# Two transformer blocks on one chip: modulation and projection weights laid out by part, the first norm's transposes ahead of its scale products, and a zero fill shared with ScalarE

## The chip, the cores and the metric

The kernel runs on the 8 cores of one Trainium2 chip. Each core takes one of the 8 batch elements (a 256 x 256 float32 array x) and runs the same program with its own copy of all weights; the cores do not speak to each other. The metric is the device time of one execution in microseconds (us), set by the slowest core. Each core has five engines that run their own instruction streams and wait for each other through semaphores: TensorE (PE, matrix products, its weight loads are shown as PEld), VectorE (DVE), ScalarE (ACT), GpSimd (POOL) and SyncE (SP, which here only issues DMAs).

## The reference

Two blocks of the same plan, with different attention and feed-forward parts. Each block gets six modulation vectors from a condition vector c of 256 numbers per batch element:

```python
mod = (silu(c) @ wmod).reshape(8, 6, 1, 256)       # wmod is 256 x 1536
sa, ca, ga, sb, cb, gb = (mod[:, i] for i in range(6))
ga = sign(ga) * max(abs(ga), 0.25)                 # gb likewise; sign(0) is +1
h = layernorm(x) * (1 + ca) + sa
x = x + ga * attention(h)
h = layernorm(x) * (1 + cb) + sb
x = x + gb * feed_forward(h)
```

Layer 0: 16 heads of width 16 with rotary positions on half of each head, softmax without a mask, then a mixture of 16 experts (176 wide, the six of highest score per token, weighted by their softmax score). Layer 1: differential attention (16 query heads, 4 key/value heads, two softmaxes per head, a causal mask, a group norm over tokens), then a gated feed-forward part of 1024. All inputs and the output are float32.

## The kernel before

**Parts of the program.** Every engine's program is written out by hand, in the order in which the engine is to work; nothing is moved by a scheduler. The parts come in the same order on all engines: first norm and modulation of layer 0, projection to q, k and v, attention, second norm and router, mixture of experts, then the same for layer 1.

**The first microseconds.** TensorE runs 14 matrix products on a tile of zeros (`keep_clock`, L107) to have its clock up. DVE clears that tile, then clears the halves of `k_pad` that no key fills (`v.memset`, L1775, two instructions of 64 partitions x 2048), then takes the mean and variance of x (`norm_vector`, L236 and L240). ScalarE issues the loads of x and of the first constants, applies Silu to the condition vectors (L1669, `cond_silu`), loads a second table of functions (L1670) and makes 1/sqrt(var + eps) with Ln and Exp (L254, L257). DVE then writes the normalised x (`ln_xn`, L245).

**From the modulation to h.** `modulation_tensor` (L153) multiplies 128 x 128 blocks of the modulation weights with `cond_silu`: four products for the shift, which wait for the first piece of `wmod` (`columns_in`), and four for the scale, which wait for the second (`scale_in`). `modulation_vector` (L163, L164) copies both from PSUM and adds 1 to the scale; the semaphore behind it is `mod_ready`. `norm_tensor` (L265) turns the normalised x round, so that features lie along partitions. ScalarE (L272) and DVE (L279) each write one half of h = scale * x + shift; both wait for `mod_ready` and for the transposes. `qkv_tensor_project` (L308) needs both halves.

**The DMA queue.** SP issues layer 0's loads in this order: the condition vectors, the shift part of `wmod`, the scale part, the q and k weights, the v weights, the other four parts of `wmod`, the output projection `wo`, the remaining constants and small inputs, and then tiles of the expert weights (`w_raw`, 128 x 768, L746). A piece of a matrix of 256 rows lies in SBUF as two halves of 128 rows beside each other, `[P, KD, n]` with KD = 2; in DRAM the two halves are as wide as the whole matrix, so a piece of it is two separate runs per partition:

```python
sp.dma_start(c.wmod[:, :, 0:D], args.wmod[0][:, :, 0:D]).then_inc(mo0a.columns_in, 16)
```

**GpSimd.** It clears the stacks for q and k first, then, once layer 0's q and k are done (`q0.q_lo`), splits each raw weight tile into a high part (`w_hi`, L756) and the rest (`w_lo`, L762): six tiles ahead (`EARLY_SPLITS`), and a conversion of a table (`which`) between the third and the fourth. Then it multiplies `wo` with the gate (`gate_weights`, L495).

**The end of attention.** While GpSimd splits, DVE runs the 16 maxima of the score rows and then the gate of layer 0 in four steps (`gate_vector`). The last step (L206) reads two tiles in SBUF and writes `gate0a`. Behind it on DVE stand the scalings of the attention output (L709). TensorE multiplies the scaled output with the gated `wo`, and DVE adds the result to x (`add_vector`, L474), from which the second norm goes on.

Of the kernel before, what the change touches and what calls it, by code (L numbers as in the profile page):

```python
# [69 lines left out]
A_MOD, A_GATE, B_MOD, B_GATE = 0, 2 * D, 3 * D, 5 * D  # L70
# [227 lines left out]
def qkv_tensor_project(pe, c, q):  # L298
# [3 lines left out]
    for n, (t, bank, at, lo, hi, done) in enumerate(q.products):  # L302
# [1156 lines left out]
def program(nc, args):  # L1459
    with ExitStack() as stack:  # L1460
# [125 lines left out]
        def _(sp):  # L1586
            sp.dma_start(c.cond[:], args.cond).then_inc(cond_in, 16)
            sp.dma_start(c.wmod[:, :, 0:D], args.wmod[0][:, :, 0:D]).then_inc(mo0a.columns_in, 16)
            sp.dma_start(c.wmod[:, :, D:2 * D], args.wmod[0][:, :, D:2 * D]).then_inc(mo0a.scale_in, 16)
            w_qkv0 = args.w_attn[0][:, 0:KD * QKV].rearrange("p (k n) -> p k n", k=KD)  # L1590
            sp.dma_start(c.w_qkv[:, :, 0:512], w_qkv0[:, :, 0:512]).then_inc(q0.w_in, 16)
            sp.dma_start(c.w_qkv[:, :, 512:QKV], w_qkv0[:, :, 512:QKV]).then_inc(q0.wv_in, 16)
            sp.dma_start(c.wmod[:, :, 2 * D:], args.wmod[0][:, :, 2 * D:]).then_inc(mo0b.columns_in, 16)
# [342 lines left out]
```

## Time and profile before

| | us |
|---|---|
| median of 3 runs | 188.83 (188.40 to 189.12) |
| the profiled execution | 189.47 |
| its span, slowest core (core 4) | 187.4 |
| spans of its eight cores | 185.5 to 187.4 |

| engine, core 4 | busy us | share of the span |
|---|---|---|
| PE | 173.5 | 93% |
| PEld | 137.9 | 74% |
| DVE | 119.7 | 64% |
| ACT | 106.5 | 57% |
| POOL | 93.6 | 50% |

The span runs from a core's first instruction to its last; the execution's time is a little longer than the longest span. The profile shows one execution. Busy shares are means over stages that are bound by different things: from about 56 us on, the expert products keep TensorE full, whereas in the first 12 us it is filled with products on zeros while it waits for loads. What ends a wait is read from the chain of waits and from the timelines.

### The profile page before, as it was taken

How to read it: one execution, taken by the hardware profiler on the slowest of the kernel's cores; microseconds unless marked ns; L12 is line 12 of the kernel's file. 1: busy time of each engine (PE TensorE's matmuls, PEld its weight loads, DVE VectorE, ACT ScalarE, POOL GpSimd, SP SyncE). 2: the span in 40 equal slices, each digit the busy share in tenths (PEclk: the TensorE clock that was granted, in tenths of full speed). 3: DMA queues.
4: the chain of work that ended last, by engine and by line, in shares of the span. 5: the costliest groups of instructions: out<-in, count | busy, mean ns of one | idle time of the engine just before them, and what ended most of it. 6: DMA issues, size and time to landing. Idle time of an engine off the chain costs nothing.

```text
span 187.4 us, 3902 instructions; the slowest of 8 cores (185.5 to 187.4 us)
## 1 busy us (share of the span) xinstructions
PE 173.5 (93%) x1376; PEld 137.9 (74%) x1381; DVE 119.7 (64%) x308; ACT 106.5 (57%) x232; POOL 93.6 (50%) x97
## 2 busy tenths in 40 slices
PE   7898999879899999999999999798999888999992
PEld 2455896546599999999998887665565555789982
DVE  5528896774767666555555789698663566645543
ACT  4327968674358666666666329915667873154340
POOL 8821599981008888888885046482365730000000
PEclk9999999999999999999999999999999999999999
DMA  4999444350001799999997100000000000000001
GB/s 97 242 302 296 172 122 131 87 169 1 0 0 41 183 268 244 245 256 263 227 299 230 57 0 0 3 0 2 1 7 1 4 2 0 3 0 0 3 0 56
DMA packets 9458, 18.82 MB, mean 100 GB/s; under 512 B 1440, under 2 KB 4288, under 8 KB 9440
## 3 DMA queue, kind: packets, MB, share of 16 engines
q1 hardware_dynamic: 9152, 18.24, 34.4%
q10 hardware_dynamic: 288, 0.34, 0.7%
q8 instruction: 11, 0.18, 0.4%
q14 instruction: 7, 0.06, 0.1%
HBM read 18.28 MB, written 0.26 MB: 99 GB/s over the span
## 4 chain that ended last, share of the span: by engine, by line
PE 71%; DVE 10%; ACT 7%; issue 5%; DMA 5%; SPq 1%; POOL 1%; DVEq 0%; ACTq 0%; POOLq 0%
PE ps L822 22%; PE ps L863 10%; PE ps L1174 5%; DMA wmod<-in_wmod 4%; PE ps L153 3%; PE ps L107 3%; PE ps L308 3%; PE ps L1163 2%; PE ps L608 2%; PE ps L549 2%; PE ps L1124 2%; PE ps L595 2%; PE ps L1207 2%; PE ps L434 2%; PE ps L852 1%
## 5 line engine op out<-in xcount | busy, mean ns | idle before, releaser
L762 POOL TENSOR_TENSOR w_lo<-w_raw,w_hi 128x768 fp32r<-128x768 f32 x30 | 55.4, 1853 | 32.0 <-ACT w_hi L754 23.7
L822 PE MATMUL ps<-q_rows,w_hi 128*128 128x256 f32 x240 | 44.5, 284 | 0.0
L822 PEld LDWEIGHTS ps<-q_rows,w_hi 128*128 128x128 f32 x240 | 37.4, 192 | 0.4 <-issue 0.4
L822 PE MATMUL ps<-q_rows,w_lo 128*128 128x256 f32 x120 | 33.7, 283 | 0.0
L863 PE MATMUL ps<-w_hi,q_rows 128*128 128x256 f32 x120 | 26.2, 285 | 0.5 <-DVE q_rows L907 0.5
L754 ACT ACTIVATE w_hi<-w_raw 128x768 fp32r<-128x768 f32 x24 | 20.1, 845 | 9.3 <-PE ps L863 8.8
L822 PEld LDWEIGHTS ps<-q_rows,w_lo 128*128 128x128 f32 x120 | 23.0, 192 | 0.0
L863 PEld LDWEIGHTS ps<-w_hi,q_rows 128*128 128x128 f32 x120 | 20.7, 191 | 0.9 <-DVE q_rows L907 0.9
L899 DVE TENSOR_TENSOR ps<-probs,ps 128x256 f32<-128x256 f32 x22 | 9.4, 429 | 17.9 <-PE ps L852 17.9
L1436 POOL TENSOR_SCALAR_AFFINE_SELECT probs<-probs 128x256 f32<-128x256 f32 (+1 forms) x24 | 11.7, 492 | 13.3 <-ACT probs L1277 13.2
L875 ACT ACTIVATE probs<-ps 128x256 f32<-128x256 f32 x30 | 11.5, 384 | 11.7 <-PE ps L822 11.7
L894 DVE TENSOR_TENSOR probs<-probs,ps 128x256 f32<-128x256 f32 x30 | 12.6, 419 | 7.9 <-ACT probs L875 6.3
L107 PE MATMUL ps<-warm 128*128 128x512 bf16 x48 | 16.1, 440 | 1.4 <-DVE warm L1771 1.3
L1277 ACT ACTIVATE probs<-ps 128x512 f32<-128x512 f32 x24 | 13.7, 584 | 6.1 <-PE ps L1163 5.4
L863 PE MATMUL ps<-w_lo,q_rows 128*128 128x256 f32 x60 | 17.0, 283 | 0.0
L695 DVE TENSOR_REDUCE maxima<-ps 128x2 f32<-128x512 f32 x16 | 10.5, 688 | 2.3 <-PE ps L549 2.2
L1329 DVE TENSOR_REDUCE unit_maxima<-ps 128x2 f32<-128x512 f32 x16 | 10.4, 685 | 1.9 <-PE ps L1126 1.5
L863 PEld LDWEIGHTS ps<-w_lo,q_rows 128*128 128x128 f32 x60 | 11.5, 191 | 0.0
L308 PE MATMUL ps<-w_attn,h 128*128 128x256 f32 (+2 forms) x48 | 10.9, 383 | 0.3 <-DVE h L279 0.3
L665 ACT ACTIVATE probs<-ps 128x512 f32<-128x512 f32 x16 | 9.0, 591 | 3.3 <-PE ps L583 3.2
L308 PEld LDWEIGHTS ps<-w_attn,h 128*128 128x128 f32 x48 | 7.9, 190 | 3.6 <-issue 1.9
L107 PEld LDWEIGHTS ps<-warm 128*128 128x128 bf16 x53 | 5.8, 113 | 6.1 <-issue 3.2
(179 smaller groups left out, 352.0 us busy)
## 6 DMA issues: line engine op xcount, KB each, us to landing
w_raw<-in_w_tiles SPq DMA_DIRECT2D x30, 384.0 KB, 4.9
wmod<-in_wmod SPq DMA_DIRECT2D x8, 256.0 KB, 5.6
w_attn<-in_w_attn SPq DMA_DIRECT2D x4, 320.0 KB, 6.0
w_attn<-in_w_attn SPq DMA_DIRECT2D x2, 512.0 KB, 10.0
wmod<-in_wmod SPq DMA_DIRECT2D x1, 1024.0 KB, 10.8
x_tokens<-in_x ACTq DMA_DIRECT2D x1, 256.0 KB, 3.6
w_attn<-in_w_attn SPq DMA_DIRECT2D x1, 256.0 KB, 8.3
q_rows<-max_rows SPq DMA_DIRECT2D x16, 2.0 KB
```

The source lines that it names most:

```text
L107: pe.matmul(c.ps[:, bank, :], c.warm[:, 0:P], c.warm[:, :], start=True, stop=True)
L308: mm = pe.matmul(c.ps[:, bank, at:at + hi - lo], c.h[:, k, t * P:(t + 1) * P], c.w_qkv[:, k, lo:hi], start=(k == 0), stop=(k == KD - 1))
L695: v.tensor_reduce(c.maxima[h // PER_GROUP][:, :, h:h + 1], ps[:, row0_bank(h), :].rearrange("p (q k) -> p q k", q=BT), AX.X, ALU.max).then ...
L754: eng.activation(w.hi[t % W_SLOTS][:], w.raw[:, t % RAW_SLOTS, :], ACT.Copy).then_inc(w.hi_done, 1)
L762: g.tensor_tensor(w.lo[t % W_SLOTS][:], w.raw[:, t % RAW_SLOTS, :], w.hi[t % W_SLOTS][:].bitcast(F32), ALU.subtract)\
L822: mm = pe.matmul(c.ps[:, up_bank(n), part * T:(part + 1) * T], a[:, at:at + P], b[:, k, :], start=(first and e == 0), stop=(last and e == ...
L863: mm = pe.matmul(c.ps[:, y_bank(t), 0:D], a[:, n % 2, t * P:(t + 1) * P], b[:, 2 * KD * P:], start=(n == m.first and e == 0), stop=(n == m ...
L875: a.activation(c.silu[:, n % 2, :], c.ps[:, up_bank(n), 0:T], ACT.Silu).then_inc(m.sems.silu_done, 1)
L894: v.tensor_tensor(c.act[:, n % 2, :], c.silu[:, n % 2, :], c.ps[:, up_bank(n), T:2 * T], ALU.mult)\
L1277: a.activation(c.probs[:, m % PROB_SLOTS, :], ps[:, key_bank(m), :], ACT.Exp, scale=SCALE).then_inc(o.exp_done, 1)
L1329: v.tensor_reduce(o.maxima[p][:, 1, i:4:2], by_half(bank), AX.X, ALU.max).then_inc(o.max_done, 1)
L1436: g_.affine_select(out=at, in_=at, compare_op=ALU.is_ge, fill=0.0, base=0, pattern=[[0, count], [1, P]], channel_multiplier=-1).then_inc(o ...
```

## The change

- `wmod` gets the shape `[P, 6, KD, D]`, in SBUF and in DRAM (`by_part`): the six parts one after the other, each with its two halves beside each other. The q, k, v weights are kept as two blocks, q and k (512 columns) and v (256). Every piece that SP loads is then one run per partition: 2 KB instead of 2 x 1 KB for a part of `wmod` and for v, 4 KB instead of 2 x 2 KB for q and k, 8 KB instead of 2 x 4 KB for the last four parts of `wmod`. Layer 1's six pieces of `wmod` change likewise. The bytes are the same.
- The load of the condition vectors goes from the head of SP's queue to ScalarE's, between x and the first constants.
- On TensorE `norm_tensor` goes between the shift and the scale products; the two zero products between these are gone, and three stand ahead of the projection instead of two.
- DVE clears one half of `k_pad`; the other half is written by ScalarE in four copies of zeros (64 partitions x 512), between its Exp and its half of h. TensorE waits for five fills instead of two.

```diff
@@ program
-        c.wmod = sb("wmod", [P, KD, 6 * D], F32)
+        c.wmod = sb("wmod", [P, PARTS, KD, D], F32)
-        c.w_qkv = w_attn[:, 0:KD * QKV].rearrange("p (k n) -> p k n", k=KD)
+        c.w_qkv = [w_attn[:, KD * lo:KD * hi].rearrange("p (k n) -> p k n", k=KD) for lo, hi in ((0, BANK), (BANK, QKV))]
@@ sync
-            sp.dma_start(c.cond[:], args.cond).then_inc(cond_in, 16)
-            sp.dma_start(c.wmod[:, :, 0:D], args.wmod[0][:, :, 0:D]).then_inc(mo0a.columns_in, 16)
-            sp.dma_start(c.wmod[:, :, D:2 * D], args.wmod[0][:, :, D:2 * D]).then_inc(mo0a.scale_in, 16)
...
+            sp.dma_start(c.wmod[:, 0, :, :], args.wmod[0][:, 0, :, :]).then_inc(mo0a.columns_in, 16)
+            sp.dma_start(c.wmod[:, 1, :, :], args.wmod[0][:, 1, :, :]).then_inc(mo0a.scale_in, 16)
+            sp.dma_start(w_attn[:, 0:KD * BANK], args.w_attn[0][:, 0:KD * BANK]).then_inc(q0.w_in, 16)
+            sp.dma_start(w_attn[:, KD * BANK:KD * QKV], args.w_attn[0][:, KD * BANK:KD * QKV]).then_inc(q0.wv_in, 16)
+            sp.dma_start(c.wmod[:, 2:, :, :], args.wmod[0][:, 2:, :, :]).then_inc(mo0b.columns_in, 16)
@@ tensor
             modulation_tensor(pe, c, mo0a, 0, KD)
-            keep_clock(pe, c, 7, 2)
-            modulation_tensor(pe, c, mo0a, KD, 2 * KD)
             pe.wait_ge(consts_in, 16)
             norm_tensor(pe, c, norm0a)
-            keep_clock(pe, c, 7, 2)
+            modulation_tensor(pe, c, mo0a, KD, 2 * KD)
+            keep_clock(pe, c, 7, 3)
             qkv_tensor_project(pe, c, q0)
             qkv_tensor_turn(pe, c, q0, 0, 6)
-            pe.wait_ge(pads_set, 2)
+            pe.wait_ge(pads_set, 5)
@@ scalar
             a.dma_start(c.x[:], args.x).then_inc(x_in, 16)
+            a.dma_start(c.cond[:], args.cond).then_inc(cond_in, 16)
...
             norm_scalar_rstd(a, c, norm0a)
+            a.wait_ge(warm_set, 1)
+            for piece in range(4):
+                a.activation(c.k_pad[1][0:64, 2 * piece:2 * piece + 2, :],
+                             c.warm[0:64, :].rearrange("p (j n) -> p j n", j=2), ACT.Copy).then_inc(pads_set, 1)
             norm_scalar(a, c, norm0a)
@@ vector
-            for half in range(2):
-                other = slice(64 * (1 - half), 64 * (1 - half) + 64)
-                v.memset(c.k_pad[half][other, :, :].bitcast(F32), 0.0).then_inc(pads_set, 1)
+            v.memset(c.k_pad[0][64:P, :, :].bitcast(F32), 0.0).then_inc(pads_set, 1)
@@ kernel
+    def by_part(m):
+        return halves(m).reshape(128, 2, 6, 256).transpose(0, 2, 1, 3)
```

TensorE's program from its start to the projection (L308), before the change; the first L153 row is the shift, the second the scale, and L265 is the transposes:

```order
L107 MATMUL ps<-warm 128x512 x14
L153 MATMUL ps<-cond_silu,wmod 128x64 x4
L107 MATMUL ps<-warm 128x512 x2
L153 MATMUL ps<-cond_silu,wmod 128x64 x4
L265 MATMUL ps<-consts_t,ln_xn 128x128 x4
L107 MATMUL ps<-warm 128x512 x2
L308 MATMUL ps<-w_attn,h 128x512 x4
```

The same stretch of TensorE's program after it:

```order
L107 MATMUL ps<-warm 128x512 x14
L153 MATMUL ps<-cond_silu,wmod 128x64 x4
L265 MATMUL ps<-consts_t,ln_xn 128x128 x4
L153 MATMUL ps<-cond_silu,wmod 128x64 x4
L107 MATMUL ps<-warm 128x512 x3
L308 MATMUL ps<-w_attn,h 128x512 x4
```

The transposes went ahead of the scale products, and of the four products on zeros between the shift and the projection three are left.

ScalarE's program from its start to its half of h (L272), before the change; DMA rows are issues on ScalarE's own queue:

```order
L1666 DMA x_tokens<-in_x 128x512
L1667 DMA consts_t<-in_consts 128x160
L1669 ACT_TABLE_LOAD
L1669 ACTIVATE cond_silu<-cond 128x4
L1670 ACT_TABLE_LOAD
L254 ACTIVATE ln_log_var<-ln_moments,eps 128x1 x2
L257 ACTIVATE ln_rstd<-ln_log_var 128x1 x2
L272 ACTIVATE h<-ps,shift0a,scale0a 128x256
```

The same stretch of ScalarE's program after it:

```order
L1664 DMA x_tokens<-in_x 128x512
L1665 DMA cond<-in_cond 128x4
L1666 DMA consts_t<-in_consts 128x160
L1668 ACT_TABLE_LOAD
L1668 ACTIVATE cond_silu<-cond 128x4
L1669 ACT_TABLE_LOAD
L254 ACTIVATE ln_log_var<-ln_moments,eps 128x1 x2
L257 ACTIVATE ln_rstd<-ln_log_var 128x1 x2
L1674 ACTIVATE k_pad<-warm 64x512 x4
L272 ACTIVATE h<-ps,shift0a,scale0a 128x256
```

One DMA issue and four copies of zeros came in, both ahead of ScalarE's half of h.

SP's queue from its start to the output projection's weights, before the change (a shape 128x2x256 is two runs of 256 float32 per partition):

```order
L1587 DMA cond<-in_cond 128x4
L1588 DMA wmod<-in_wmod 128x2x256
L1589 DMA wmod<-in_wmod 128x2x256
L1591 DMA w_attn<-in_w_attn 128x2x512
L1592 DMA w_attn<-in_w_attn 128x2x256
L1593 DMA wmod<-in_wmod 128x2x1024
L1594 DMA w_attn<-in_w_attn 128x1024
```

The same stretch of SP's queue after it:

```order
L1588 DMA wmod<-in_wmod 128x512
L1589 DMA wmod<-in_wmod 128x512
L1590 DMA w_attn<-in_w_attn 128x1024
L1591 DMA w_attn<-in_w_attn 128x512
L1592 DMA wmod<-in_wmod 128x2048
L1593 DMA w_attn<-in_w_attn 128x1024
```

The load of cond left SP's queue, and the five loads behind it are one run per partition.

## Rows read from the trace of the kernel before

**Rows 1.** Cores: span from first to last instruction, mean granted TensorE clock.

```profile
core 3: 186.5 us, clock 0.998
core 4: 187.4 us, clock 0.999
```

**Rows 2.** Timeline, core 4: start us, us, engine, line, what [idle before <- releaser].

```profile
10.75 0.54 DVE L279 TENSOR_SCALAR h<-ps,scale0a,shift0a 128x256 f32<-128x256 f32 x1 [0.30 <-PE ps L265]
20.86 0.83 POOL L756 CAST w_hi<-w_raw 128x768 fp32r<-128x768 f32 x1 [2.90 <-DMA w_raw<-in_w_tiles]
...
37.62 1.83 POOL L762 TENSOR_TENSOR w_lo<-w_raw,w_hi 128x768 fp32r<-128x768 f32 x1
37.99 1.74 DVE L206 SCALAR_TENSOR_TENSOR gate0a<-gate_sign,gate_size 128x256 f32<-128x256 f32 x1
...
46.58 0.85 DVE L474 TENSOR_TENSOR x_tokens<-x_tokens,ps 128x256 f32<-128x256 f32 x2 [0.79 <-PE ps L608]
```

**Rows 3.** Timeline, core 3, the same instructions.

```profile
10.63 0.54 DVE L279 TENSOR_SCALAR h<-ps,scale0a,shift0a 128x256 f32<-128x256 f32 x1 [0.30 <-PE ps L265]
19.12 0.84 POOL L756 CAST w_hi<-w_raw 128x768 fp32r<-128x768 f32 x1 [0.97 <-DMA w_raw<-in_w_tiles]
...
35.86 1.83 POOL L762 TENSOR_TENSOR w_lo<-w_raw,w_hi 128x768 fp32r<-128x768 f32 x1
37.90 0.42 DVE L206 SCALAR_TENSOR_TENSOR gate0a<-gate_sign,gate_size 128x256 f32<-128x256 f32 x1
...
45.52 0.85 DVE L474 TENSOR_TENSOR x_tokens<-x_tokens,ps 128x256 f32<-128x256 f32 x2 [0.79 <-PE ps L608]
```

**Rows 4.** Chain of waits, core 4: start us, us, what.

```profile
2.00 6.97 DMA wmod<-in_wmod
...
9.11 1.07 PE ps L153 x8
10.19 0.46 PE ps L265 x4
```

**Rows 5.** Timeline, core 4, first 11 us (ACTq and SPq are queues that issue DMAs).

```profile
0.80 0.41 ACTq L1666 DMA_DIRECT2D x_tokens<-in_x  x1
0.80 0.39 SPq L1587 DMA_DIRECT2D cond<-in_cond  x1
...
1.25 5.62 PE L107 MATMUL ps<-warm 128*128 128x512 bf16 x14 [1.25 <-DVE warm L1771]
1.26 0.70 SPq L1588 DMA_DIRECT2D wmod<-in_wmod  x1
...
3.92 0.20 ACT L1669 ACTIVATE cond_silu<-cond 128x4 f32<-128x4 f32 x1 [0.92 <-DMA cond<-in_cond]
3.95 1.76 DVE L1775 MEMSET k_pad<- 64x2048 f32 x1 [0.48 <-issue]
4.14 1.28 ACT L1670 ACT_TABLE_LOAD   x1
...
6.89 0.33 ACT L257 ACTIVATE ln_rstd<-ln_log_var 128x1 f32<-128x1 f32 x2
...
7.11 0.74 DVE L245 TENSOR_SCALAR ln_xn<-x_tokens,ln_moments,ln_rstd 128x256 f32<-128x256 f32 x2 [0.46 <-ACT ln_rstd L257]
...
10.30 0.15 DVE L164 TENSOR_SCALAR scale0a<-ps 128x2 f32<-128x2 f32 x1
```

**Rows 6.** DMA issues, core 4: queue, count, KB each, us from issue to landing.

```profile
x_tokens<-in_x ACTq DMA_DIRECT2D x1, 256.0 KB, 3.6
```

**Rows 7.** Groups by form, ScalarE, core 4: count | busy us, mean ns | idle before.

```profile
L445 ACT ACTIVATE k_pad<-ps 64x512 fp32r<-64x512 f32 x10 | 5.9, 593 | 0.4 <-PE ps L434 0.2
```

**Rows 8.** Stretches, core 4: busy us of PE, PEld, DVE, ACT, POOL; PEclk, DMA share, GB/s.

```profile
4.00:6.50 2.50, 2.50 (x8) 0.86 (x6) 2.44 (x5) 1.41 (x2) 2.44 (x5) 1.00 0.65 143
7.00:9.00 2.00, 1.51 (x10) 1.04 (x10) 0.74 (x2) 0.22 (x2) 1.31 (x5) 1.00 0.99 271
18.00:20.00 2.00, 1.99 (x19) 1.75 (x18) 1.50 (x4) 1.95 (x5) 0.00 (x0) 1.00 0.98 360
```

More of the change, by code:

```diff
@@ L69 @@
 MASKED = -1e30
-A_MOD, A_GATE, B_MOD, B_GATE = 0, 2 * D, 3 * D, 5 * D
+A_MOD, A_GATE, B_MOD, B_GATE, PARTS = 0, 2, 3, 5, 6
 C_ID = 0
@@ L123, in modulation_parts @@
         mo.sems, mo.i, mo.layer, mo.part = shared, i, i // 2, "ab"[i % 2]
-        mo.base = (A_MOD, B_MOD)[i % 2]
-        mo.gate_base = (A_GATE, B_GATE)[i % 2]
+        mo.part_of = (A_MOD, B_MOD)[i % 2]
+        mo.gate_part = (A_GATE, B_GATE)[i % 2]
         mo.gate_bank = (7, 6, 3, 3)[i]
@@ L153, in modulation_tensor @@
             mm = pe.matmul(c.ps[:, mo.columns_bank, mo.columns_at + COLS * j:mo.columns_at + COLS * (j + 1)],
-                           c.wmod[:, k, mo.base + j * P:mo.base + (j + 1) * P],
+                           c.wmod[:, mo.part_of + j // KD, k, (j % KD) * P:(j % KD + 1) * P],
                            c.cond_silu[:, mo.layer, k:k + 1].to_broadcast([P, COLS]), start=(k == 0), stop=(k == KD - 1))
@@ L173, in gate_tensor @@
         mm = pe.matmul(c.ps[:, mo.gate_bank, 0:D], c.cond_wide[:, mo.layer, k, :],
-                       c.wmod[:, k, mo.gate_base:mo.gate_base + D], start=(k == 0), stop=(k == KD - 1))
+                       c.wmod[:, mo.gate_part, k, :], start=(k == 0), stop=(k == KD - 1))
     if last == KD:
@@ L307, in qkv_tensor_project @@
         for k in range(KD):
-            mm = pe.matmul(c.ps[:, bank, at:at + hi - lo], c.h[:, k, t * P:(t + 1) * P], c.w_qkv[:, k, lo:hi],
+            mm = pe.matmul(c.ps[:, bank, at:at + hi - lo], c.h[:, k, t * P:(t + 1) * P],
+                           c.w_qkv[lo // BANK][:, k, lo % BANK:lo % BANK + hi - lo],
                            start=(k == 0), stop=(k == KD - 1))
@@ L1608, in _ @@
                 if t in BESIDE[:6]:
-                    piece = slice(D * BESIDE.index(t), D * BESIDE.index(t) + D)
-                    sp.dma_start(c.wmod[:, :, piece], args.wmod[1][:, :, piece])\
+                    part = BESIDE.index(t)
+                    sp.dma_start(c.wmod[:, part, :, :], args.wmod[1][:, part, :, :])\
                         .then_inc(mo1a.columns_in if t in BESIDE[:2] else mo1b.columns_in, 16)
@@ L1903, in attention_weights @@
     def attention_weights(qkv, wo):
-        return _np.concatenate([halves(qkv).reshape(128, -1), halves(wo).reshape(128, -1)], axis=1)
+        return _np.concatenate([halves(m).reshape(128, -1) for m in (qkv[:, 0:512], qkv[:, 512:768], wo)], axis=1)
+    def by_part(m):
+        return halves(m).reshape(128, 2, 6, 256).transpose(0, 2, 1, 3)
     consts, which = constants()
@@ L1910 @@
                                for core in range(CORES)])
-    args.wmod = [give("wmod0", halves(a["L0_wmod"])), give("wmod1", halves(a["L1_wmod"]))]
+    args.wmod = [give("wmod0", by_part(a["L0_wmod"])), give("wmod1", by_part(a["L1_wmod"]))]
     wo0 = _np.zeros((16, 32, 256), _np.float32)
```

4 lines of the change are left out of this document (removed).

## The prediction

> **What bounds the kernel now.** I read the spans of the cores first, then the timelines of the slowest core (4) and of one that is 0.9 us shorter (3), then the chain of waits back to the first microsecond, then the DMA share by stretch. From the moment at which attention's result is added to x (DVE, L474) the rest takes the same time on both cores: 187.4 - 46.58 = 140.8 us on core 4 and 186.5 - 45.52 = 141.0 us on core 3 [rows 1 to 3]. The other six repeat it. So the change is worth what it moves L474, one for one.
>
> Two chains lead to L474. **The pace**: from the first norm's output h (L279), through projection, scores and softmax. On core 3 it sets the end: 45.52 - 10.63 = 34.9 us [rows 3]. **The weight split**: GpSimd waits for the first raw weight tile, splits six tiles, and holds back the DVE instruction that makes gate0a (L206). On core 3 GpSimd's last w_lo ends at 37.69, before gate0a's start at 37.90, and gate0a takes 0.42 us. On core 4 w_lo runs until 37.62 + 1.83 = 39.45, gate0a starts at 37.99 and takes 1.74 us, ending 0.28 us after w_lo [rows 2, 3]. There L474 comes 46.58 - 20.86 = 25.7 us after the first split, and the split started after 2.90 us of waiting for its DMA [rows 2]. With h for the start of L279 and R for that of the first split:
>
> L474 = the later of h + 34.9 and R + 25.7.
>
> Core 4 gives 10.75 + 34.9 = 45.65 by pace and 20.86 + 25.7 = 46.56 by split: the DMA queue sets it. Core 3 gives 45.53 and 44.82: the pace sets it.
>
> The profiled execution took 189.47 us, 2.07 more than its span, and lies 0.64 above the median of 188.83.
>
> **The change part by part: h.** On core 4 the scale half of the modulation weights, issued at 2.00, landed at 8.97, and the products started at 9.11 (1.07 us); the transposes stood behind them (0.46) [rows 4], while mod_ready was done beside them (L164, 10.30 + 0.15 [rows 5]). With the transposes ahead, h starts after L164 and no longer after the transposes: 10.75 - 10.45 = 0.30 less about 0.05 of handover, a gain of 0.25. The two warm matmuls that stood between the products go and one is added behind: the transposes take their place.
>
> The landing moves too. The cond DMA leaves SP's queue: its issue from 0.80 to 1.19 and the gap to 1.26 put all of SP's DMAs 0.46 us earlier. Two runs per partition become one, and the issue of the first should go from 0.70 us to the 0.41 us that x, one run per partition, takes on ScalarE's queue [rows 5]. With a landing at 7.5 to 8.0 the next thing is late: the 14 warm matmuls end at 1.25 + 5.62 = 6.87 [rows 5]. Behind them: 1.07 for the shift products, 0.46 for the transposes, 1.07 for the scale products, 0.27 until the end of L164 (10.45 - 10.18 [rows 4, 5]). That is 9.74 at most, and 9.5 if the products run without gaps. I take h = 9.6, a gain of 1.15 on core 4. Were the landing as late as before, the gain would be 0.25.
>
> **ScalarE and DVE before h.** DVE drops one zero fill (1.76 us from 3.95), which until now the first statistics waited for; after it they wait for x, which lands 0.80 + 3.6 = 4.4 [rows 5, 6]. That does not bring h forward by itself: ScalarE's second table load becomes the late one. cond now stands behind x on ScalarE's queue, so I put it at 4.4 to 4.6 instead of 3.92 [rows 5]; 0.20 for Silu and 1.28 for the load give 6.1, and Ln and Exp (0.7) end near 6.9 instead of 7.22. Normalised x is then ready at 7.55 instead of 7.85, in time for the transposes at 7.94. The four zero fills cost ScalarE 4 x 0.593 = 2.37 us by the nearest row, a 64x512 copy [rows 7]: 6.9 + 2.4 = 9.3. h on ScalarE waits for mod_ready until about 9.5, so they hide, with 0.2 us to spare. If that cover goes, each further 0.1 us is paid in h.
>
> **R.** The first weight tile stands behind everything SP loads for layer 0. Its gain has three terms. The head start is 0.46. Idle: from 4.0 to 6.5 us the DMA engines were only 0.65 busy, at 143 GB/s, 0.35 x 2.5 = 0.88 us unused. Rate: with the engines full, the stretch 7 to 9, where 1 KB runs are common, moved 271 GB/s and 18 to 20, with the 3 KB runs of weight tiles, 360 [rows 8]. The shift, scale and value weights (768 KB, 786 kB, in 1 KB runs) cost 2.90 us at the one and 2.18 at the other: up to 0.72. So R gains from 0.46 (runs don't matter) to 2.06. Runs of 2 KB lie between the rows' sizes, so I take about half of the last two terms: 1.2 us. No trace of before has 8 KB runs, which the last 1 MB of modulation weights gets; I cost them at nothing between the ends, 271 and 360 GB/s on 1049 kB, which is 0.96 us wide.
>
> The Trainium skill (DMA: Bandwidth & Descriptors, Specifications) puts the smallest transfer for full line rate at 512 B. By that rule 1 KB and 2 KB runs move alike and only the head start is left. The trace does not agree: 271 against 360 GB/s at a share of 0.98 to 0.99 [rows 8].
>
> Nothing else should show. Layer 1's modulation pieces become one run each, but land beside a product stage that is bound by TensorE. The wait for five zero fills instead of two stands behind the projection and its transposes on TensorE, which start after h, and is met at 9.3.
>
> **Sum.** For the profiled execution: R = 20.86 - 1.2 = 19.66, L474 = 45.4; h = 9.6 gives 44.5. So 45.4 + 140.8 + 2.07 = 188.3, 1.2 less. Where the split is late by less, as at the median, 188.83 - 1.2 = 187.6. Below that the pace is a floor: 44.5 + 140.9 + 2.07 = 187.5. Between the two I predict 187.7 us.
>
> **Rivals.** First: **the layout gives nothing** and the stream gains the head start alone. For it: bytes are unchanged, and the idle of 4 to 6.5 us may be start-up that no layout fills. Against it: the two rates of rows 8. R gains 0.46 and h 0.25 to 0.7: 188.4 at the median. Chance 0.22. The skill's 512 B rule would give this one.
>
> Second: **the transfers gain all of it** (2.06) and the pace alone sets the end, at its best, with ScalarE's fills at 9.3 as the bound of h: 9.3 + 34.9 + 140.9 + 2.07 = 187.2. For it: 0.35 of the engines idle. Against it: some of that idle is latency. Chance 0.13.
>
> Third, on the other side: **ScalarE becomes the bound before h**, since cond, the table load and the four fills stand in one line there. For it: only 0.2 us of slack, and no row of before has a copy of that form (bfloat16 from SBUF). Against it: ScalarE copies of other forms keep near 0.6 us for 512 elements. It turns slower than before in this execution only from h = 46.58 - 34.9 = 11.7, that is from 1.2 us per fill; at 1.4 us per fill they end at 12.5, and the time is 12.5 + 34.9 + 140.9 + 2.07 = 190.4. Chance 0.05.
>
> **How the numbers follow.** The forecast has 0.60, with 187.3 to 188.2 as its own range. 0.5% is about what a measurement of this kernel can tell from no change: below 187.89 is faster, above 189.77 slower. Of the forecast's 0.60, 0.48 lies below 187.89, and with the second rival's 0.13 faster has 0.61; the rest of it, 0.12, with the first rival's 0.22 gives 0.34 for the same; the third gives 0.05 for slower. The range of 187.0 to 188.8 takes in the second rival below and the first above, with the spread of the runs (0.4 us) around them.
>
> **What would show it.** In the changed profile L474 should start near 44.5 to 45.4 on the slowest core and the rest stay at 140.8 to 141.0. h should start at 9.4 to 9.7, the four fills end before it, and the transposes lie between the two groups of modulation products. The first split should start by 19.7 on the latest core. The 4 to 6.5 us stretch should be clearly above 143 GB/s. The prediction is wrong if R stays above 20, if ScalarE's h is released by its own fills, or if a load of 8 KB runs holds back the first weight tile.

## The result and the profile after

The change made the kernel slower: 193.23 us (median of 4 runs, 193.07 to 193.58) against 188.98 (188.40 to 189.89) beside it, a ratio of 1.0231 with a 95% interval of 1.0208 to 1.0254. The profiled execution took 193.58 us, 1.78 over its longest span. Some executions of the kernel before and of the experiments, one each of e6 and e7 among them, took 203 to 210 us, with a granted clock of 0.82 to 0.90 on two or four cores; the ratios leave them out, the medians of e1 to e4 do not.

Spans and granted clocks (columns as in [rows 1]):

```profile
core 1: 186.4 us, clock 1.000
core 2: 186.1 us, clock 1.000
core 3: 191.8 us, clock 0.982
core 4: 190.7 us, clock 0.982
core 5: 186.2 us, clock 0.998
```

Three cores take 186.1 to 186.4 us, no more than a fast core of the kernel before; the slowest has lost 5.3 us against the same core in [rows 1]. The cores now differ from each other by 5.7 us, and the long ones have a lower clock. The timeline of core 3 answers to [rows 3] and [rows 5]:

```profile
6.72 0.75 DVE L236 BATCH_NORM_STATS2 ln_stats<-x_tokens 128x6 f32<-128x256 f32 x2 [3.25 <-DMA x_tokens<-in_x]
...
8.13 0.21 ACT L1668 ACTIVATE cond_silu<-cond 128x4 f32<-128x4 f32 x1 [4.65 <-DMA cond<-in_cond]
...
8.36 1.28 ACT L1669 ACT_TABLE_LOAD   x1
8.39 1.10 PE L153 MATMUL ps<-cond_silu,wmod 128*128 128x64 f32 x8 [1.02 <-ACT cond_silu L1668]
...
10.04 0.33 ACT L257 ACTIVATE ln_rstd<-ln_log_var 128x1 f32<-128x1 f32 x2
10.27 0.73 DVE L245 TENSOR_SCALAR ln_xn<-x_tokens,ln_moments,ln_rstd 128x256 f32<-128x256 f32 x2 [2.46 <-ACT ln_rstd L257]
10.28 2.18 ACT L1674 ACTIVATE k_pad<-warm 64x512 fp32r<-64x512 bf16 x4
...
12.12 1.11 PE L265 MATMUL ps<-consts_t,ln_xn 128*128 128x128 f32 x4 [2.62 <-DMA consts_t<-in_consts]
13.02 1.81 PE L153 MATMUL ps<-cond_silu,wmod 128*128 128x64 f32 x8
...
15.13 0.57 ACT L272 ACTIVATE h<-ps,shift0a,scale0a 128x256 f32<-128x256 f32 x1 [2.67 <-DVE scale0a L164]
15.13 0.54 DVE L279 TENSOR_SCALAR h<-ps,scale0a,shift0a 128x256 f32<-128x256 f32 x1
...
23.79 0.83 POOL L757 CAST w_hi<-w_raw 128x768 fp32r<-128x768 f32 x1 [5.38 <-DVE q_stack L408]
...
43.21 0.42 DVE L206 SCALAR_TENSOR_TENSOR gate0a<-gate_sign,gate_size 128x256 f32<-128x256 f32 x1
50.83 0.85 DVE L475 TENSOR_TENSOR x_tokens<-x_tokens,ps 128x256 f32<-128x256 f32 x2 [0.79 <-PE ps L609]
```

Read from the top. x lands at 6.6 and cond at 8.1, where [rows 5] had ScalarE's Silu at 3.92. ScalarE's line (Silu, table load, Ln, Exp) starts 4 us later for it. Normalised x is complete at 11.00, but the transposes wait until 12.12 for the first constants, which hold the identity. On five of the eight cores they start within 0.05 us of the constants' landing, so there they are the load that ends the wait; on the other three normalised x comes 0.2 to 0.5 us later still. Two groups of products on TensorE take nearly twice their time: the transposes 1.11 us instead of 0.61, and the scale products 1.81 instead of 1.07 [rows 4]. The 0.61 is from the timeline of core 4 before the change; the 0.46 of [rows 4] is only the part of the transposes that stood behind the products in the chain.

```profile
10.02 0.61 PE L265 MATMUL ps<-consts_t,ln_xn 128*128 128x128 f32 x4
```

h starts at 15.13 instead of 10.63 [rows 3]. The fills end at 12.46 and are not what h waits for. The weight split no longer waits for its DMA but for DVE's q_stack, and gate0a takes 0.42 us: after h it is the pace that sets the end.

Why the products are slow is seen in the windows (columns as in [rows 8]). Core 3 first, then core 2, one of the short ones:

```profile
4.00:6.50 2.50, 2.50 (x7) 0.90 (x6) 0.00 (x0) 0.00 (x0) 2.44 (x5) 1.00 0.84 213
9.50:10.50 1.00, 0.00 (x0) 0.00 (x0) 0.23 (x1) 0.99 (x6) 0.00 (x0) 1.00 0.88 262
...
10.00:11.00 1.00, 0.00 (x0) 0.00 (x0) 0.73 (x2) 1.00 (x5) 0.00 (x0) 0.80 0.97 338
...
10.50:17.50 7.00, 5.38 (x17) 3.65 (x18) 1.67 (x7) 2.52 (x5) 2.69 (x2) 0.51 0.99 319
18.00:20.00 2.00, 2.00 (x6) 0.91 (x5) 0.90 (x4) 0.39 (x1) 0.41 (x2) 1.00 0.89 344
```

```profile
9.50:10.50 1.00, 1.00 (x9) 0.63 (x8) 0.33 (x3) 0.66 (x3) 1.00 (x1) 1.00 1.06 295
10.50:17.50 7.00, 5.97 (x21) 3.29 (x20) 4.63 (x14) 3.47 (x8) 1.49 (x4) 1.00 0.97 307
```

On core 3 TensorE did nothing from 9.49 to 12.12, and from 10.5 to 17.5 the mean granted clock was 0.51, close to the lower level of 1.2 GHz; from 18 to 20 it was 1.00 again. On core 2 the engine was busy through the same stretch and the clock stayed at 2.4 GHz.

So core 3's time splits against the forecast's own pace (transposes at 7.94, h 9.6, L474 at 44.5, 187.5 us): transposes 12.12 - 7.94 = 4.18 late; from transposes to h 15.13 - 12.12 = 3.01 instead of 1.66, 1.35 more; from h to the addition to x (L475 now) 35.70 instead of 34.9, 0.80 more; the rest 140.97, as before; 0.29 less over the span. 187.5 + 4.18 + 1.35 + 0.80 - 0.29 is 193.5, and 193.58 was measured. The first term is late loads; the next two lie in, or begin in, the stretch of the low clock. What made the loads late was the question for the experiments.

### The profile page after: what moved, and what is told of

The parts are those of the page before. It is cut to its first block, busy times and chain, and to the rows that moved or that the text cites. A ratio compares the mean times of both kernels' runs of the same rounds, so it can differ in the third digit from the quotient of the medians.

```text
span 191.8 us, 3908 instructions; the slowest of 8 cores (186.1 to 191.8 us)
## 1 busy us (share of the span) xinstructions
PE 176.3 (92%) x1380; PEld 139.5 (73%) x1380; DVE 116.9 (61%) x307; ACT 108.7 (57%) x236; POOL 93.5 (49%) x97
## 4 chain that ended last, share of the span: by engine, by line
PE 72%; DVE 8%; ACT 7%; DMA 6%; issue 3%; POOL 1%; ACTq 0%; SPq 0%; DVEq 0%; POOLq 0%
PE ps L823 21%; PE ps L864 10%; DMA consts_t<-in_consts 5%; PE ps L1175 5%; PE ps L107 4%; PE ps L153 3%; PE ps L308 3%; PE ps L596 2%; PE ps L1164 2%; PE ps L609 2%; PE ps L584 2%; PE ps L550 2%; PE ps L1125 2%; PE ps L1208 2%; PE ps L265 2%
## 5 line engine op out<-in xcount | busy, mean ns | idle before, releaser
L823 PE MATMUL ps<-q_rows,w_hi 128*128 128x256 f32 x240 | 44.5, 284 | 0.0
L107 PE MATMUL ps<-warm 128*128 128x512 bf16 x52 | 18.5, 462 | 1.3 <-DVE warm L1774 1.3
L1437 POOL TENSOR_SCALAR_AFFINE_SELECT probs<-probs 128x256 f32<-128x256 f32 (+1 forms) x24 | 11.7, 490 | 13.4 <-ACT probs L1278 13.3
L876 ACT ACTIVATE probs<-ps 128x256 f32<-128x256 f32 x30 | 11.5, 384 | 11.7 <-PE ps L823 11.7
L696 DVE TENSOR_REDUCE maxima<-ps 128x2 f32<-128x512 f32 x16 | 10.5, 688 | 2.3 <-PE ps L550 2.2
L308 PE MATMUL ps<-w_attn,h 128*128 128x256 f32 (+2 forms) x48 | 11.6, 398 | 0.0
L1330 DVE TENSOR_REDUCE unit_maxima<-ps 128x2 f32<-128x512 f32 x16 | 10.4, 685 | 2.0 <-PE ps L1127 1.5
L308 PEld LDWEIGHTS ps<-w_attn,h 128*128 128x128 f32 x48 | 8.2, 199 | 3.9 <-issue 2.4
## 6 DMA issues: line engine op xcount, KB each, us to landing
w_attn<-in_w_attn SPq DMA_DIRECT2D x1, 256.0 KB, 10.5
```

Source lines behind the costliest of these rows:

```text
L107: pe.matmul(c.ps[:, bank, :], c.warm[:, 0:P], c.warm[:, :], start=True, stop=True)
L696: v.tensor_reduce(c.maxima[h // PER_GROUP][:, :, h:h + 1], ps[:, row0_bank(h), :].rearrange("p (q k) -> p q k", q=BT), AX.X, ALU.max).then ...
L823: mm = pe.matmul(c.ps[:, up_bank(n), part * T:(part + 1) * T], a[:, at:at + P], b[:, k, :], start=(first and e == 0), stop=(last and e == ...
L876: a.activation(c.silu[:, n % 2, :], c.ps[:, up_bank(n), 0:T], ACT.Silu).then_inc(m.sems.silu_done, 1)
L1330: v.tensor_reduce(o.maxima[p][:, 1, i:4:2], by_half(bank), AX.X, ALU.max).then_inc(o.max_done, 1)
L1437: g_.affine_select(out=at, in_=at, compare_op=ALU.is_ge, fill=0.0, base=0, pattern=[[0, count], [1, P]], channel_multiplier=-1).then_inc(o ...
```

## The experiments

Two theories. **Turns**: the loads of ScalarE's queue and of SP's queue are served by turns, run for run, so that a load lands together with what stands beside it on the other queue, however few bytes it has. **Bytes or layout**: longer runs, or more bytes outstanding on SP's queue, hold ScalarE's loads back. In the kernel after, every core shows pairs. The DMA views of the first two loads of SP's queue (L1588 shift, L1589 scale) and of ScalarE's (L1664 x, L1665 cond), core 3: how long the issue took (ns), when it began, and the time to landing (us).

```profile
L1588 SPq DMA_DIRECT2D wmod<-in_wmod x1: 389/389/389, 0.8 to 0.8; - x1
DMA to landing us min/median/max: 5.6/5.6/5.6
L1664 ACTq DMA_DIRECT2D x_tokens<-in_x x1: 408/408/408, 0.8 to 0.8; - x1
DMA to landing us min/median/max: 5.8/5.8/5.8
L1589 SPq DMA_DIRECT2D wmod<-in_wmod x1: 411/411/411, 1.3 to 1.3; - x1
DMA to landing us min/median/max: 6.7/6.7/6.7
L1665 ACTq DMA_DIRECT2D cond<-in_cond x1: 453/453/453, 1.2 to 1.2; - x1
DMA to landing us min/median/max: 6.9/6.9/6.9
```

x lands 0.2 us behind the shift weights, and cond, 2 KB in all, 0.2 us behind the 256 KB of the scale weights. The third pair is looser: on the eight cores the constants land 0.2 to 1.2 us behind the query and key weights. The table gives landings (issue plus time to landing, us, lowest and highest of eight cores of one execution, to 0.1) and the start of h for both kernels and the runs that follow; "qk" are the query and key weights, and a part issued as two loads (e10) counts as landed with the second.

| kernel | x | cond | constants | shift | scale | qk | h |
|---|---|---|---|---|---|---|---|
| before | 3.5–4.4 | 3.2–4.1 | 3.7–4.9 | 6.6–7.6 | 7.7–9.0 | 8.7–10.8 | 9.7–10.8 |
| after | 4.6–7.5 | 5.7–8.2 | 8.2–12.1 | 4.4–7.3 | 5.5–8.0 | 8.0–10.8 | 10.4–15.1 |
| e1 cond back | 3.5–4.2 | 3.3–3.9 | 5.8–7.6 | 5.6–7.4 | 7.3–8.1 | 8.8–9.8 | 9.1–10.2 |
| e2 cond's move alone | 3.4–4.1 | 4.6–5.8 | 6.9–8.9 | 4.5–5.6 | 6.7–9.1 | 9.2–11.1 | 8.8–10.9 |
| e3 layout alone | 3.5–4.2 | 3.1–4.0 | 5.3–7.6 | 5.1–7.4 | 7.3–8.1 | 8.9–9.7 | 9.1–10.5 |
| e4 all but the layout | 3.8–4.6 | 4.5–5.7 | 6.9–8.9 | 4.4–5.6 | 6.9–9.1 | 8.8–10.8 | 9.3–10.7 |
| e5 order and fills alone | 3.5–4.4 | 3.2–4.2 | 3.7–4.6 | 6.5–7.1 | 7.7–8.8 | 9.3–10.6 | 9.6–10.3 |
| e7 cond last | 4.4–7.3 | 8.6–11.3 | 6.1–8.5 | 4.2–7.1 | 5.9–8.3 | 8.3–10.4 | 14.3–17.0 |
| e9 cond first | 6.7–8.4 | 3.7–4.4 | 9.0–10.4 | 3.6–4.2 | 6.4–8.2 | 8.8–10.2 | 11.2–13.6 |
| e10 halves | 4.1–5.2 | 4.9–6.3 | 6.6–7.1 | 4.7–6.0 | 7.3–8.1 | 9.4–10.2 | 9.4–10.8 |
| e8 constants on SP | 3.4–4.3 | 3.0–3.4 | 6.9–8.8 | 4.7–6.8 | 6.6–7.8 | 8.8–10.1 | 9.2–10.6 |

### e1: the change with cond left where it was

The kernel after with cond's load taken from ScalarE's queue and put back at the head of SP's.

```diff
+            sp.dma_start(c.cond[:], args.cond).then_inc(cond_in, 16)
-            a.dma_start(c.cond[:], args.cond).then_inc(cond_in, 16)
```

> The changed kernel with the load of cond back at the head of SP's queue; ScalarE's queue then holds x and the first constants, as before the change. Theory of turns (the two queues take turns run by run on the DMA engines, so that the n-th load of ScalarE's queue lands with the n-th load of SP's): x goes beside cond's 16-byte runs and lands at 3.5 to 4.5 us instead of 4.6 to 7.5, the constants go beside the shift weights and land at 5 to 6.5 instead of 8.2 to 12.1; ScalarE's first norm is done by 7.2, TensorE's clock does not fall, h starts at 9.4 to 9.8 on all cores, and the time is 187.3 to 188.2 us. Rival (long runs: the new layout alone crowds ScalarE's queue out, wherever cond stands): x still lands after 6 us on the slow cores, and the time stays above 191 us.

Measured: 188.34 us, ratio 0.9972 [0.9957, 0.9988]. One line undone takes back the whole loss. cond lands beside x at 3.3 to 4.2 and everything behind it follows; core 3 again:

```profile
3.41 0.20 ACT L1668 ACTIVATE cond_silu<-cond 128x4 f32<-128x4 f32 x1 [0.41 <-DMA cond<-in_cond]
3.89 0.75 DVE L236 BATCH_NORM_STATS2 ln_stats<-x_tokens 128x6 f32<-128x256 f32 x2 [0.42 <-DMA x_tokens<-in_x]
5.31 0.33 ACT L257 ACTIVATE ln_rstd<-ln_log_var 128x1 f32<-128x1 f32 x2
5.55 2.17 ACT L1674 ACTIVATE k_pad<-warm 64x512 fp32r<-64x512 bf16 x4
7.54 1.08 PE L153 MATMUL ps<-cond_silu,wmod 128*128 128x64 f32 x8 [1.63 <-DMA wmod<-in_wmod]
8.45 0.61 PE L265 MATMUL ps<-consts_t,ln_xn 128*128 128x128 f32 x4
...
10.20 0.55 DVE L279 TENSOR_SCALAR h<-ps,scale0a,shift0a 128x256 f32<-128x256 f32 x1
```

The shift weights are now what TensorE waits for, and no core's mean clock is under 0.996.

### e2, e3, e4, e5: which parts it takes

e2 is the kernel before with only cond's load moved to ScalarE's queue; e3 the kernel before with only the layout by part; e4 the kernel after without the layout; e5 the kernel before with only the order on TensorE and the split fill. Each diff is the piece of the change that is applied, or for e4 taken back, at its first lines.

```diff
e2, on before:
-            sp.dma_start(c.cond[:], args.cond).then_inc(cond_in, 16)
+            a.dma_start(c.cond[:], args.cond).then_inc(cond_in, 16)
```

> The kernel before with one edit: cond's load goes to ScalarE's queue, between x and the first constants. Theory of turns: a 256 KB part of the modulation weights is 256 runs of 1 KB here, twice as many turns of half the length, so x lands with the first half of the shift weights (about 5 us), cond with their second half (about 6.5) and the constants with the first half of the scale weights (about 7.5); the second table load ends at 8, normalised x is ready near 9.5, and since the transposes stand behind the scale products in this order, h starts at 10.5 to 11: 188.5 to 190 us. Rival (long runs): nothing of the layout is changed, x lands at 3.5 to 4.5 and cond right behind it: 188.3 to 188.8. Rival (the move alone does all of the harm): cond at 8 as in the changed kernel, 192 us or more.

```diff
e3, on before:
-        c.wmod = sb("wmod", [P, KD, 6 * D], F32)
+        c.wmod = sb("wmod", [P, PARTS, KD, D], F32)
...
```

> The kernel before with the layout by part alone: cond stays at the head of SP's queue, the order on TensorE and the zero fills on DVE are as before. Theory of turns: x lands at 3.5 to 4.5, the constants with the shift weights at 5 to 6.5; the scale weights land at 6 to 8 instead of 7.7 to 9.0, the first split on GpSimd is no longer held by its DMA; normalised x is ready at 7.85 as before (DVE's two fills end at 5.7), transposes behind the scale products: h at 9.7 to 10.2 on the slowest core, 187.8 to 188.5 us. Rival (long runs): x after 6 us on the slow cores, over 190 us.

```diff
e4, on after:
-        c.wmod = sb("wmod", [P, PARTS, KD, D], F32)
+        c.wmod = sb("wmod", [P, KD, 6 * D], F32)
...
```

> The changed kernel without the layout (two runs per partition as before): cond on ScalarE's queue, transposes ahead of the scale products, four fills on ScalarE. Theory of turns: the landings of the run with cond's move alone (cond about 6.5 us, constants about 7.5), and the fills now stand behind a rstd that is ready at 8.8 only: they end at 11, so ScalarE's half of h starts at 11: 189 to 190.5 us, TensorE's clock falling on the latest cores at most. Rival (long runs): everything as forecast for the changed kernel but the DMA gain, 188.0 to 188.6. Rival (the move alone): 192 us or more.

```diff
e5, on before:
-            modulation_tensor(pe, c, mo0a, KD, 2 * KD)
             pe.wait_ge(consts_in, 16)
             norm_tensor(pe, c, norm0a)
+            modulation_tensor(pe, c, mo0a, KD, 2 * KD)
...
+            a.wait_ge(warm_set, 1)
+            for piece in range(4):
...
```

> The kernel before with the transposes ahead of the scale products and the four zero fills on ScalarE; layout and cond as before. Theory of turns: the first landings are those of before (x 3.6 to 4.4 us, scale weights 7.7 to 9.0), rstd is ready at 5.5, the fills end by 8, h starts 0.2 to 0.3 earlier than before on each core, and the first weight split still waits for its DMA, so the time stays within 0.3 us of before: 188.4 to 188.9. Rival (these two edits cost part of the loss): above 189.5.

| kernel | us | ratio to before |
|---|---|---|
| e2 cond's move alone | 188.92 | 1.0005 [0.9979, 1.0031] |
| e3 layout alone | 188.61 | 0.9988 [0.9974, 1.0001] |
| e4 all but the layout | 188.76 | 1.0004 [0.9987, 1.0021] |
| e5 order and fills alone | 188.32 | 0.9980 [0.9961, 0.9999] |

Neither the move nor the layout does harm alone; the loss needs both. That fits turns: with two runs per partition the shift weights would give x their first half's turns and cond their second half's, and x still lands at 3.4 to 4.6 (e2, e4). With one run per partition of 2 KB, x itself ends with the shift weights and cond with the scale weights. cond at the head of SP's queue shifts every pair by one: in e1 and e3 the constants land 0.2 us behind the shift weights on every core. The order and the fills alone are 0.2% faster, with an interval that just clears 1 (e5); the intervals of e1, e3 and e5 overlap, so which edit brings the small gain of e1 is not shown.

No run has the move and the layout with TensorE's order of before, so what the new order adds to the loss is not measured. An estimate: on core 4 of the kernel before h started 0.73 us after the transposes (10.02 to 10.75), because the scale products were done by then; on core 3 of the kernel after it started 3.01 us after them. Up to 2.3 us of that core's loss, part of it the price of the clock, may hang on the order.

### e6: the clock

The kernel after with ten more warm matmuls between the shift products and the wait for the constants, and two more at the start.

```diff
-            keep_clock(pe, c, 7, 14)
+            keep_clock(pe, c, 7, 16)
...
             modulation_tensor(pe, c, mo0a, 0, KD)
+            keep_clock(pe, c, 7, 10)
             pe.wait_ge(consts_in, 16)
```

> The changed kernel with twelve more products on zeros: two at its start and ten behind the shift products, so that TensorE is busy while it waits for the transposes' operands. If the lower clock is a part of the loss: TensorE is granted 2.4 GHz again on the cores where it fell, the transposes, the scale products and the projection run at the durations of before (0.6, 0.84 to 1.07, 3.7 us instead of 1.1, 1.6, 4.2), the loads land as late as in the changed kernel (cond to 8.2, constants to 12.1), and the time falls by 1.3 to 2.2 us, to 191.0 to 191.9. If the clock is no part of it: 193 or more.

Measured: 191.12 (profiled), 191.46 and 193.40 us, ratio 1.019 [1.0127, 1.0253]. The slowest core of the profiled execution up to h, core 5:

```profile
9.67 2.32 PE L107 MATMUL ps<-warm 128*128 128x512 bf16 x10
11.82 0.60 PE L265 MATMUL ps<-consts_t,ln_xn 128*128 128x128 f32 x4
12.26 1.00 PE L153 MATMUL ps<-cond_silu,wmod 128*128 128x64 f32 x8
...
13.56 0.54 DVE L279 TENSOR_SCALAR h<-ps,scale0a,shift0a 128x256 f32<-128x256 f32 x1
```

With TensorE kept busy every core's clock is 0.996 to 1.000, and transposes to h take 1.74 us again instead of 3.01. The loads are as late as in the kernel after (cond up to 8.4, constants up to 10.8), and so is most of the loss. From h to the addition every core takes 34.86 to 34.88. The clock is a consequence of the late loads, and a part of their price: 3.01 - 1.74 = 1.27 and 35.70 - 34.88 = 0.82, about 2.1 us on core 3 of the kernel after. The slowest core's addition starts at 48.44 instead of 50.83: 2.1 for the clock, and 0.3 because the transposes start at 11.82 instead of 12.12. Two of the three executions lie in the range that I expected, 191.0 to 191.9; in the third one core took 191.6 us at a mean clock of 0.990, so the repair did not hold there. The ten matmuls also stand ahead of the transposes: on core 5 these start at 11.82, where the constants had landed by 9.9 and normalised x was complete at 11.3.

### e7, e9: another order on ScalarE's queue

The kernel after with ScalarE's loads as x, constants, cond (e7) and as cond, x, constants (e9); one execution each.

> The changed kernel with ScalarE's three loads in the order x, constants, cond. Theory of turns: the places count and not the bytes ahead: the constants (80 KB) land with the scale weights (5.6 to 8.1 us), cond (2 KB) with the q and k weights (8 to 11), two to three us later than in the changed kernel; the slowest core loses about that much, 195 to 197 us. Rival (ScalarE's queue moves bytes at a small share): cond lands within 0.5 us of where the constants do.

> The changed kernel with ScalarE's three loads in the order cond, x, constants. Theory of turns: cond lands with the shift weights (4.5 to 6 us), although it has 2 KB and nothing ahead of it, x with the scale weights (5.6 to 8.1) and the constants with the q and k weights (8 to 12): the constants stay the last, and the time stays at 191.5 to 193.5 us. Rival (share of bytes): cond at 3.2 to 4, x at 4.5 to 5, as early as before the change, 189 to 190.

Measured: e7 195.55 us, e9 192.05. The pairs stay and only their members change. In e7 the constants land 0.2 us behind the scale weights on every core, and cond, last, at 8.6 to 11.3, 0.2 to 1.2 behind the query and key weights. In e9, core 4:

```profile
4.24 0.21 ACT L1668 ACTIVATE cond_silu<-cond 128x4 f32<-128x4 f32 x1 [0.76 <-DMA cond<-in_cond]
8.15 0.75 DVE L236 BATCH_NORM_STATS2 ln_stats<-x_tokens 128x6 f32<-128x256 f32 x2 [4.68 <-DMA x_tokens<-in_x]
10.38 0.66 PE L265 MATMUL ps<-consts_t,ln_xn 128*128 128x128 f32 x4 [3.02 <-DMA consts_t<-in_consts]
```

cond is early there, and x, in cond's old place, waits for the scale weights. I had put cond at 4.5 to 6; it came at 3.7 to 4.4, 0.2 us behind the shift weights, which landed at 3.6 to 4.2 themselves, presumably because they shared the engines with 2 KB instead of x's 256 KB. By bytes that is no surprise; that the two land together fits turns.

### e10: the same layout, issued in halves

The kernel after, queues and layout as they are, but the shift part and the scale part issued as two loads of 1 KB runs each. The lines left out make the waits count both loads.

```diff
...
-            sp.dma_start(c.wmod[:, 0, :, :], args.wmod[0][:, 0, :, :]).then_inc(mo0a.columns_in, 16)
-            sp.dma_start(c.wmod[:, 1, :, :], args.wmod[0][:, 1, :, :]).then_inc(mo0a.scale_in, 16)
+            for k in range(KD):
+                sp.dma_start(c.wmod[:, 0, k, :], args.wmod[0][:, 0, k, :]).then_inc(mo0a.columns_in, 16)
+            for k in range(KD):
+                sp.dma_start(c.wmod[:, 1, k, :], args.wmod[0][:, 1, k, :]).then_inc(mo0a.scale_in, 16)
```

> The kernel after, with ScalarE's queue as it is there (x, cond, consts), but the shift part and the scale part each issued as two loads of 1 KB runs (one per half of k) in place of one load of 2 KB runs. Bytes, layout in memory and what stands ahead on either queue stay. Theory of turns (the two queues answer by turns, run for run, so a load ends together with what stands beside it on the other queue): x now stands beside the first half of the shift weights, cond beside its second half, consts beside the first half of the scale weights: x 3.5 to 4.6, cond 4.5 to 5.8, consts 6 to 8, h 9.3 to 10.7, no fall of the clock, 188.3 to 189.0 us, the time of the kernel after without its layout. Rival (the layout in memory, or the bytes that SP has outstanding, holds ScalarE's loads back): x 5 to 7, cond 6 to 8, consts 8 to 12, 191 to 193.5 us as after.

Measured: 188.85 us, ratio 1.0019 [1.0003, 1.0035]. Core 4, the two loads of the shift part, then what x and cond release:

```profile
L1589 SPq DMA_DIRECT2D wmod<-in_wmod x2: 379/394/408, 0.8 to 1.2; - x2
DMA to landing us min/median/max: 3.9/4.3/4.7
```

```profile
5.32 0.75 DVE L236 BATCH_NORM_STATS2 ln_stats<-x_tokens 128x6 f32<-128x256 f32 x2 [1.84 <-DMA x_tokens<-in_x]
6.16 0.20 ACT L1670 ACTIVATE cond_silu<-cond 128x4 f32<-128x4 f32 x1 [2.67 <-DMA cond<-in_cond]
8.85 0.67 PE L265 MATMUL ps<-consts_t,ln_xn 128*128 128x128 f32 x4 [1.32 <-DVE ln_xn L245]
10.66 0.54 DVE L279 TENSOR_SCALAR h<-ps,scale0a,shift0a 128x256 f32<-128x256 f32 x1
```

The layout in memory, the bytes and ScalarE's queue are those of the kernel after, and 4.4 of its 193.23 us are gone. On core 4 x lands at 5.2, between the two landings of the shift part (4.7 and 6.0), and cond at 6.1, right behind the second. x, cond and h go beyond the late edge of what turns asked for (x to 5.2 against 4.6, cond to 6.3 against 5.8, h to 10.8 against 10.7). The rival theory, which wanted 191 to 193.5, falls: the layout in memory is not the cause, but how many runs the neighbours on SP's queue have. e10 has twice as many runs in twice as many loads, e4 twice as many in the same loads; neither has the loss.

### e8 and e11: a better place for the constants, and e1 again

e8 is e1 with the first constants moved from ScalarE's queue to SP's, behind the scale weights. e11 is e1 once more.

```diff
+            sp.dma_start(c.consts[:, 0:C_FIRST], args.consts[:, 0:C_FIRST]).then_inc(consts_in, 16)
-            a.dma_start(c.consts[:, 0:C_FIRST], args.consts[:, 0:C_FIRST]).then_inc(consts_in, 16)
```

> The kernel after with cond back at the head of SP's queue and the first constants moved to SP's queue, behind the scale weights; ScalarE's queue has x alone. Theory of turns: behind x nothing stands beside SP's loads, so shift lands near 5 (5.6 to 7.4 with constants beside it), scale near 6.5, consts near 7; the warm matmuls then bound TensorE and h starts at 9.0 to 9.4 on every core; by h + 34.9 and + 140.9 + 2.07 at most 187.3, and 187.3 to 188.2 us as far as the weight split still holds the end. Rival (the landing of shift does not hang on the constants): shift 5.6 to 7.4 as before, consts later than 7.5, h 9.3 to 10.5, 188.2 to 188.8 us.

> The kernel after with cond back at the head of SP's queue, once more, in more rounds and beside the version with the constants moved: 188.1 to 188.5 us, 0.996 to 0.999 of the time before, if the first measurement (188.34) holds; within 0.1% of the time before if that was chance.

Measured: e8 188.04 us, ratio 0.9977 [0.9967, 0.9988]; e11 188.23, ratio 0.9972 [0.9958, 0.9987]. e11 repeats e1: the change with cond left on SP's queue beats the kernel before by 0.3%, by the interval of five rounds. e8 beats it too, and is not told apart from e11. I had expected the shift weights near 5 and h at 9.0 to 9.4; the shift weights came at 4.7 to 6.8, on the mean of the cores 6.0, against 6.2 in e11 and 6.5 in e1, which are the same kernel. So freeing them of a neighbour of 80 KB gives less than I expected, and no more than two executions of one kernel differ by. On six of the eight cores the transposes then wait for the constants, which land at 6.9 to 8.8.

So turns tell which loads land together, but not how soon, and how a turn is counted stays open. The constants of e5 land with x, at 3.7 to 4.6, where half of the shift weights' runs should stand beside them; those of e2 land between 0.6 us before the scale weights and 1.1 after them; those of e10 land 0.8 to 1.5 us behind the half of the scale weights that should stand beside them. No run told a run from a group of runs as the unit.

## Why the prediction was wrong, step by step

**The step that failed** is the one on ScalarE and DVE before h: "cond now stands behind x on ScalarE's queue, so I put it at 4.4 to 4.6", with x "which lands 0.80 + 3.6 = 4.4". I carried x's landing over from [rows 6] because its place on its own queue had not changed, and cost cond by the bytes ahead of it there. What set both was what stood beside them on the other queue, and the change had altered that twice: the load in front of SP's weights was gone, and each of those weights had become half as many runs, twice as long. Measured: x at 4.6 to 7.5 and cond at 5.7 to 8.2. The constants, which the prediction did not cost at all, landed at 8.2 to 12.1, and on core 3 theirs was the wait that ended last, at 12.12 against 11.00 for normalised x; putting the transposes ahead of the scale products put the wait for them ahead too. The fall of TensorE's clock, 2.1 us on core 3, had no term in the sum either.

**The rivals.** The third named the right place, ScalarE's line before h, and the right point, a loss from h = 11.7. Its price was that of fills of 1.4 us. They took 2.18 us for four, under the 2.37 of [rows 7], and h waited for them on no core. What made the line late was its head, cond; at 0.05 the case was priced by the wrong mechanism. I had asked of cond only whether it comes behind x, not what happens if x comes later.

**What held.** The place at which the time is decided: from h to the addition to x took 34.85 to 34.99 us on five of the eight cores of the kernel after (35.7 to 36.4 on the three of the lowest clock), and 140.97 us remained after it on core 3. A step that moves h moves the end one for one, where the pace sets it. The fills hid, the transposes stood between the two groups of products, and the stretch from 4 to 6.5 moved 213 GB/s on core 3 and 179 on core 4 instead of 143 [rows 8]. The sign that R stays above 20 came on five cores (up to 23.79), but with another cause than the one it stood for: the first weight tile landed at 17.1 to 20.2, on the mean 1.0 us earlier than before the change (18.30 against 19.26), and it was the late h that held the split. One small term was misread: the four transposes take 0.61 us and not 0.46.

**With cond left in place** much of the rest can be read from e1 and e11, but without the head start of 0.46, as cond's issue stands at the head of SP's queue there. h came at 9.1 to 10.2, where I had 9.4 to 9.7. The slowest core's addition started at 45.29 in e1 and its execution took 188.16, for which the sum had 45.4 and 188.3. There the split still set the end on one core, in the form of [rows 2]:

```profile
19.60 0.83 POOL L757 CAST w_hi<-w_raw 128x768 fp32r<-128x768 f32 x1 [2.28 <-DMA w_raw<-in_w_tiles]
...
36.88 1.56 DVE L206 SCALAR_TENSOR_TENSOR gate0a<-gate_sign,gate_size 128x256 f32<-128x256 f32 x1
```

The first split fell from 20.86 to 19.60, the 1.2 us of the forecast, but not for its reason. The layout alone (e3) has the latest split at 20.06 and a mean over the cores of 19.17, against 19.38 before; order and fills without the layout (e5) have 19.30 and 18.59. e1 and e11 have 18.60 and 18.18. From 7 to 9 us the cores moved 325 GB/s on the mean of e1 and e11, and 303 in e5 and 286 in the kernel before, which have 1 KB runs; from 9 to 14 no more than e5. So the term of the rate, up to 0.72 us from 271 against 360 GB/s, was mis-sized: the two layouts differ by 7 to 14% in that stretch alone, and the layout gave the split 0.2 us in e3, and 0.0 and 0.4 in e1 and e11 against e5. The Trainium skill (DMA: Bandwidth & Descriptors, Specifications), whose 512 B for full line rate I had set aside on those rows, was nearer the runs. Medians of 188.34 and 188.23 are then near that of the first rival (188.4), not of the forecast (187.7); by its number, not its mechanism, as the head start from which that rival gained is missing there. Why the split came earlier in e5, whose loads are those of the kernel before, is not settled; each mean is of one execution.

## What to carry to other kernels

When a load changes its queue, or the loads of the other queue change their number of runs, write the two queues side by side and read each small load's landing from what stands beside it, not from the bytes ahead of it; in the kernel after that held within 0.3 us for the first two places on all cores but one, and loosely for the third. A 2 KB load that starts a chain belongs at the head of a queue: cond landed at 3.3 to 3.9 at the head of SP's (e1), at 3.7 to 4.4 at the head of ScalarE's (e9), and at 5.7 to 8.2 in the second place. Where a late load leaves TensorE idle, look for a fall of the granted clock and add its price to the wait, here about 2.1 us. And before a product is moved ahead of another, ask which of the two has the later operands.

## What the runs showed of the hardware

Where each load is one run per partition, loads of the two queues land in pairs, the n-th with the n-th: in the kernel after within 0.3 us for x and shift on all cores, and for cond and scale on seven of eight, and within 1.3 us for constants and query and key weights. The Trainium skill (DMA: Bandwidth & Descriptors, Queues, rings and completion order) says that each DMA engine goes round the queues that have work, a packet of several descriptors from each. The pairs agree with that. The Trainium skill (DMA: Bandwidth & Descriptors, Issuing engines are not separate DMA queues) says that issuing from several engines saves only the time of issuing. Here, with one run per partition, the queue that held 2 KB of cond was worth 4.9 us (193.23 against 188.34), and with two runs the same move cost nothing that could be measured (e2, ratio 1.0005); there the measurement decides.

On core 3 of the kernel after, TensorE stood idle from 9.49 to 12.12. The granted clock was 1.00 from 9.5 to 10.5, 0.80 from 10 to 11, so its fall began inside the idle time, and 0.51 from 10.5 to 17.5, near the level of 1.2 GHz. Against e6, where the clock stayed up, that added 1.27 and 0.82 us to the wait of 2.62.
